# One expert row per token gathered early, and the bias correction accumulated in the transposed sum

## What was changed

- Each token's two rows are ordered by their place in `y_scratch`, which is by expert. The lower one never belongs to the last expert unless the upper one did too. It is gathered for all 16 token tiles into two free slots of the weight ring once all experts but the last have stored their rows. The gates are brought into the same order.
- After the last store only the upper rows are gathered, one gather per token tile, into a ring of eight.
- VectorE adds all 16 lower rows one after another ahead of the loop of the final stage.
- The correction is no longer a matmul of its own with a VectorE addition. It is computed transposed, into the bank of the transposed sum, and `acc` is accumulated onto it by a plain matmul with the identity in place of the transpose instruction.
- Every region of the scratch begins with a zero row, so the constant row of an expert is the first row of its first tile. It is read once the last expert's first tile is stored, all eight by one queue.

```diff
-                for i in range(NT):
-                    if i >= YR:
-                        pool.wait_ge(v_sum, i - YR + 1)
-                    for k in range(2):
-                        pool.indirect_dma_start(
-                            out=y_got[:, i % YR, k, :], out_offset=None, in_=y_dram,
-                            in_offset=bass.IndirectOffsetOnAxis(ap=y_idx[:, k, i:i + 1], axis=0),
-                            bounds_check=(MAXT + 1) * ST - 1, oob_is_err=True).then_inc(d_got[i % YR], 16)
+                pool.wait_ge(a_lower, 1)
+                for i in range(NT):
+                    gather(pool, y_lower[:, i, :], 0, i, d_lower[i // YL])
+                pool.wait_ge(a_stored, 1)
+                for i in range(NT):
+                    if i >= 2 * YR:
+                        pool.wait_ge(v_sum, i - 2 * YR + 1)
+                    gather(pool, upper_slot(i), 1, i, d_got[i % (2 * YR)])
...
                         act.wait_ge(d_y, T * 16 + 16)
+                        if e == E - 1:
+
+                            act.sem_inc(a_lower, 1)
...
+                sp.wait_ge(d_y, first[E - 1] * 16 + 32)
+                for e in range(E):
+                    sp.dma_start(corr_rhs[e:e + 1, :], y_dram[bass.ds(first[e] * ST + ST, 1), :]).then_inc(d_m, 16)
...
+                def gates_by_row():
+
+                    v0, v1 = y_rows[:, 0, :], y_rows[:, 1, :]
+                    vk.inc(dve.tensor_tensor(zz[:, 0, :], v0, v1, ALU.is_lt))
+                    step(dve.tensor_tensor(zz[:, 1, :], v1, v0, ALU.is_lt))
+                    for k in range(2):
+                        vk.inc(dve.tensor_tensor(zz[:, 2, :], gate[:, 0, :], zz[:, k, :], ALU.mult))
+                        step(dve.tensor_tensor(zz[:, 3, :], gate[:, 1, :], zz[:, 1 - k, :], ALU.mult))
+                        step(dve.tensor_tensor(gate_by_row[:, k, :], zz[:, 2, :], zz[:, 3, :], ALU.add))
...
+                for i in range(NT):
+                    dve.wait_ge(d_lower[i // YL], 16 * YL)
+                    step(dve.scalar_tensor_tensor(out=acc[:, i, :], in0=y_lower[:, i, :], scalar=gate_by_row[:, 0, i:i + 1],
+                                                  in1=acc[:, i, :], op0=ALU.mult, op1=ALU.add))
                 for i in range(NT + 2):
                     if i < NT:
 
-                        dve.wait_ge(d_got[i % YR], 32 * (i // YR + 1))
-                        for k in range(2):
-                            step(dve.scalar_tensor_tensor(out=acc[:, i, :], in0=y_got[:, i % YR, k, :], scalar=gate[:, k, i:i + 1],
-                                                          in1=acc[:, i, :], op0=ALU.mult, op1=ALU.add))
-                        dve.wait_ge(e_corr, i + 1)
-                        dve.tensor_tensor(acc[:, i, :], acc[:, i, :], h_bank[0][i % 2][:, 0:L], ALU.add).then_inc(v_sum, 1)
+                        dve.wait_ge(d_got[i % (2 * YR)], 16 * (i // (2 * YR) + 1))
+                        dve.scalar_tensor_tensor(out=acc[:, i, :], in0=upper_slot(i), scalar=gate_by_row[:, 1, i:i + 1],
+                                                 in1=acc[:, i, :], op0=ALU.mult, op1=ALU.add).then_inc(v_sum, 1)
...
-                def corr(i):
-                    if i >= 2:
-                        pe.wait_ge(v_sum, i - 1)
-                    pe.matmul(h_bank[0][i % 2][:, 0:L], gxT[:, i * P:(i + 1) * P], corr_rhs[:], start=True, stop=True).then_inc(e_corr, 1)
+                def sum_T(i, c, part):
+
+                    o = bank[("t0", "t1")[i % 2]][:, c * P:(c + 1) * P]
+                    if part == 0:
+                        return pe.matmul(o, corr_rhs[:, c * P:(c + 1) * P], gxT[:, i * P:(i + 1) * P], start=True, stop=False)
+                    return pe.matmul(o, acc[:, i, c * P:(c + 1) * P], ident[:], start=False, stop=True)
...
-                corr(0)
-                corr(1)
                 for i in range(NT + 1):
                     if i < NT:
-                        pe.wait_ge(v_sum, i + 1)
                         if i >= 2:
                             pe.wait_ge(v_alo, i - 1)
                         for c in range(LC):
-                            mm = pe.transpose(bank[("t0", "t1")[i % 2]][:, c * P:(c + 1) * P], acc[:, i, c * P:(c + 1) * P], ident[:])
+                            sum_T(i, c, 0)
+                            if c == 0:
+                                pe.wait_ge(v_sum, i + 1)
+                            mm = sum_T(i, c, 1)
                         mm.then_inc(e_aT, 1)
-                        if i + 2 < NT:
-                            corr(i + 2)
```

More of the change, by code:

```diff
@@ L55, in adaln_moe_program @@
     ST = 2 * P
-    REGION = NB * SEQ + ST
+    REGION = NB * SEQ + ST + 1
     MAXT = 2 * NB * SEQ // ST + E
@@ L367, in _ @@
                              gh_tok[:, 0, :].unsqueeze(1).to_broadcast([P, (MAXT + 1) * ST // P, L])).then_inc(d_yzero, 16)
+                sp.dma_start(slots_dram.rearrange("(e r) d -> e r d", r=REGION)[:, 0, :], gh_tok[0:E, 0, :]).then_inc(d_yzero, 16)
                 for b in range(NB):
@@ L382, in _ @@
                 sp.wait_ge(d_split, 16 * NHALF)
-                sp.wait_ge(d_yzero, 16)
+                sp.wait_ge(d_yzero, 32)
             @block.gpsimd
@@ L726, in _ @@
                 step(dve.tensor_copy(ident_r[:], ident[:]))
-                step(dve.tensor_scalar(region0[:], iota_e[:, 0:E], float(REGION), None, ALU.mult))
+                step(dve.tensor_scalar(region0[:], iota_e[:, 0:E], float(REGION), 1.0, ALU.mult, ALU.add))
                 split_lo(2)
@@ L796, in _ @@
                         else:
-                            dve.wait_ge(d_yzero, 16)
+                            dve.wait_ge(d_yzero, 32)
                         dve.tensor_tensor(gh_tok[:, t, :], down_bank[t][:, 0:L], down_bias[:], ALU.add).then_inc(v_h, 1)
@@ L1077, in adaln_moe_program @@
             gate = sb("gate", [P, 2, NT])
+            gate_by_row = sb("gate_by_row", [P, 2, NT])
             zz = sb("zz", [P, 4, NT])
@@ L1084, in adaln_moe_program @@
             YR = 4
+            YL = 4
+            assert B0[E - 1] % RING < 8 and NEB % RING <= 8 and NT * L == 2 * 4 * LC * BLK
+            y_lower = ring_late[:, 8 - EARLY:10 - EARLY].bitcast(F32).rearrange("p r w s (i l) -> p (r w s i) l", l=L)
             y_got = ghT[0][:].bitcast(F32).rearrange("p q (r k l) -> p (q r) k l", r=YR // 2, k=2)
@@ L1089, in adaln_moe_program @@
             d_gh, d_out = [sem("d_gh0"), sem("d_gh1")], sem("d_out")
-            d_pad, d_xs, d_y, d_m = sem("d_pad"), sem("d_xs"), sem("d_y"), [sem("d_m0"), sem("d_m1")]
-            d_got = [sem(f"d_got{r}") for r in range(YR)]
+            d_pad, d_xs, d_y, d_m = sem("d_pad"), sem("d_xs"), sem("d_y"), sem("d_m")
+            d_got = [sem(f"d_got{r}") for r in range(2 * YR)]
+            d_lower, a_lower = [sem(f"d_lower{g}") for g in range(NT // YL)], sem("a_lower")
             pk, vk = Sem(sem("pk")), Sem(sem("vk"))
@@ L1100, in adaln_moe_program @@
             e_count, v_count = sem("e_count"), sem("v_count")
-            e_gxT, v_gxT, e_corr, v_sum = sem("e_gxT"), sem("v_gxT"), sem("e_corr"), sem("v_sum")
+            e_gxT, v_gxT, v_sum = sem("e_gxT"), sem("v_gxT"), sem("v_sum")
             e_aT, a_ahi, v_alo, e_up, v_up = sem("e_aT"), sem("a_ahi"), sem("v_alo"), sem("e_up"), sem("v_up")
@@ L1130, in first_tiles @@
                     e = len(first)
-                    first.append(eng.value_load(route_i[0:1, 0, e:e + 1], min_val=e, max_val=MAXT))
+                    first.append(eng.value_load(route_i[0:1, 0, e:e + 1], min_val=e, max_val=MAXT - E + e))
             def rows(dram, first):
@@ L1139, in load_blocks, with upper_slot, gather @@
                     load_slot(eng, ring_slot(k % RING), k, d_we[expert_of(k)])
[L1141 to L1146, removed]
+            def upper_slot(i):
+                return y_got[:, i % (2 * YR) // 2, i % 2, :]
+            def gather(pool, to, k, i, done):
+                pool.indirect_dma_start(
+                    out=to, out_offset=None, in_=y_dram,
+                    in_offset=bass.IndirectOffsetOnAxis(ap=y_idx[:, k, i:i + 1], axis=0),
+                    bounds_check=(MAXT + 1) * ST - 1, oob_is_err=True).then_inc(done, 16)
             block = ph.enter_context(nc.Block())
@@ L1169, in _ @@
                 for e in range(E):
-                    r = sp.value_load(route_i[0:1, 1, e:e + 1], min_val=e * REGION, max_val=(e + 1) * REGION - ST)
+                    r = sp.value_load(route_i[0:1, 1, e:e + 1], min_val=e * REGION + 1, max_val=(e + 1) * REGION - ST)
                     sp.dma_start(rows(slots_dram, r), y_slots[:]).then_inc(d_pad, 16)
@@ L1173, in _ @@
                 first_tiles(sp, first, E)
-                image_row = [sp.value_load(route_i[0:1, 2, e:e + 1], min_val=ST, max_val=(MAXT + 1) * ST - 1) for e in range(0, E, 2)]
                 sp.wait_ge(d_pad, 16 * E)
@@ L1184, in _ @@
                 sp.dma_start(x_slots[:], rows(slots_dram, 0)).then_inc(d_xs, 16)
```

(37 more changed lines are left out.)

## The program it belongs to

```python
for k in range(TOP_K):
    mask = jax.nn.one_hot(topi[..., k], E, dtype=h.dtype)
    acc = jnp.zeros_like(h)
    for e, (w1, b1, w2, b2) in enumerate(expert_params):
        hm = h * mask[..., e:e + 1]
        acc = acc + (_gelu(_gelu(hm) @ w1 + b1) @ w2 + b2)
    out = out + acc * gate[..., k:k + 1]
out = out + 0.1 * (_gelu(_gelu(h) @ shared_w1 + shared_b1) @ shared_w2 + shared_b2)
out = out @ up_w + up_b
out = out + (_gelu(x) @ core_w + core_b)
```

## Where the time went without the edit

| | us |
|---|---|
| median of 3 runs | 864.15 (857.6 to 867.06) |
| the profiled execution's own time | 857.51 |
| its span | 855.6 |
| TensorE busy | 765.8 (89%) |
| VectorE busy | 562.0 (66%) |
| ScalarE busy | 410.0 (48%) |
| GpSimd busy | 166.6 (19%) |

### Profiler output for the unedited kernel

How to read it: one execution, slowest core, us unless ns; L and a number is a source line. 1 busy time by engine, 2 the same in 40 slices (tenths; PEclk the granted TensorE clock), 3 DMA queues, 4 the chain that set the end, 5 groups by cost and what they waited for, 6 DMA issues and landing times. The chain is left out here.

```text
span 855.6 us, 14896 instructions
## 1 busy us (share of the span) xinstructions
PE 765.8 (89%) x5393; PEld 691.0 (81%) x5393; DVE 562.0 (66%) x1309; ACT 410.0 (48%) x740; POOL 166.6 (19%) x165
## 2 busy tenths in 40 slices
PE   7669999999899999999999998986779989999697
PEld 7448898888888888888988987875669879999464
DVE  3777758858857866866876875747535435545487
ACT  3584465465365465565465464443434434444111
POOL 0404003033122122132121220014000100000374
PEclk9979999999999999999999998997979989999799
DMA  7449103413312312322321326107925732111154
GB/s 276 171 155 355 50 13 111 142 46 111 111 62 105 121 73 87 111 99 86 113 99 62 117 94 234 75 25 259 381 86 210 267 113 64 50 48 49 55 185 166
DMA packets 49421, 107.75 MB, mean 126 GB/s; under 512 B 5433, under 2 KB 25290, under 8 KB 46546
## 3 DMA queue, kind: packets, MB, share of 16 engines
q1 hardware_dynamic: 38266, 76.28, 25.4%
q0 software_dynamic: 5376, 25.17, 8.0%
q10 hardware_dynamic: 5720, 5.51, 1.9%
HBM read 59.23 MB, written 47.71 MB: 125 GB/s over the span
## 5 line engine op out<-in xcount | busy, mean ns | idle before, releaser
L926 PE MATMUL ps_pv<-v_rows,att 128*128 128x96 f32 x1024 | 134.9, 277 | 8.8 <-ACT att L515 8.2
L926 PEld LDWEIGHTS ps_pv<-v_rows,att 128*128 128x128 f32 x1024 | 126.8, 194 | 13.0 <-ACT att L515 7.4
L697 DVE TENSOR_REDUCE rowmax<-ps_s 128x2 f32<-128x512 f32 x128 | 87.9, 688 | 35.6 <-PE ps_s L881 35.4
L515 ACT ACTIVATE att<-ps_a 128x512 f32<-128x512 f32 x128 | 75.2, 593 | 55.8 <-PE ps_a L906 55.7
L814 PE MATMUL ps_mm<-early,xt_hi 128*128 128x512 f32 x180 | 82.0, 456 | 16.3 <-DVE xt_lo L631 12.2
L433 POOL TENSOR_TENSOR sq<-qkraw 128x512 f32<-128x512 f32 x32 | 35.0, 1095 | 270.9 <-ACT qkraw L493 270.7
L1292 DVE CAST hid_hi<-hid_f 128x256 fp32r<-128x256 f32 x118 | 34.5, 293 | 67.7 <-ACT hid_f L1221 66.5
L816 PE MATMUL ps_mm<-early,xt_lo 128*128 128x512 f32 x180 | 72.1, 401 | 0.0
L815 PE MATMUL ps_mm<-early,xt_hi 128*128 128x512 f32 x180 | 72.0, 400 | 0.0
L157 POOL DMA_INDIRECT slots_scratch<-gh_tok,slot_idx x32 | 42.1, 1316 | 150.3 <-DVE slot_idx L149 143.0
L906 PE MATMUL ps_a<-stacks 100*128 100x256 f32 x256 | 58.7, 311 | 1.5 <-DVE stacks L758 1.1
(11 more groups left out here) (298 smaller groups left out, 2032.2 us busy)
## 6 DMA issues: line engine op xcount, KB each, us to landing
split_scratch<-half_split SPq DMA_DIRECT2D x44, 512.0 KB, 2.9
half_src<-in_e_w SPq DMA_DIRECT2D x40, 256.0 KB, 3.2
ring_late<-split_scratch POOLq DMA_DIRECT2D x8, 1024.0 KB, 12.2
early<-split_scratch POOLq DMA_DIRECT2D x7, 1024.0 KB, 5.5
y_scratch<-gh_tok SPq DMA_DIRECT2D x1, 6400.0 KB, 22.3
early<-split_scratch SPq DMA_DIRECT2D x6, 1024.0 KB, 11.6
y_scratch<-y_slots ACTq DMA_DIRECT2D x21, 256.0 KB, 2.2
gh_tok<-slots_scratch SPq DMA_DIRECT2D x21, 256.0 KB, 2.6
```

The lines of the kernel that those rows point to most:

```text
L515: act.activation(att[:, h % 4, :], b_a[h % 2][:], ACT.Exp).then_inc(a_exp, 1)
L697: dve.tensor_reduce(rowmax[:, (h // HG) % 2, :, h % HG], b_s[h % 2][:].rearrange("p (t k) -> p t k", t=TB), AX.X, ALU.max).then_inc(v_max, 1)
L926: mm = pe.matmul(b_pv[:, o:o + PVW], att[:, h % 4, k * SEQ + t * P:k * SEQ + (t + 1) * P], v_rows[:, k, h * VW:h * VW + PVW], start=k == 0 ...
```

## Measured

Change in run time: +1.3%.

The changed kernel takes 873.14 us (median of 9 runs, 869.12 to 880.51), the kernel before 864.15 us (9 runs). The ratio is 1.0127, with a 95% interval of 1.0083 to 1.0171. It is not the quotient of the two medians, which is 1.0104: the medians are 9.0 us apart, the means of the same runs (863.13 and 874.10 us) 11.0 us, and the means give 1.0127. The profiled execution of the changed kernel took 877.66 us with a span of 875.6 us, 20 us more than that of the kernel before. That difference overstates the change: 857.51 us is as short as the shortest of the runs before (857.6 us), 877.66 us the second longest after. 9.0 us of it lie ahead of the final stage, which starts at 797.36 us in one trace and at 806.40 us in the other.

The account below looks back on a forecast made before the run. TensorE was taken to pace every final-stage tile at about 2.65 us: from 815.7, thirteen periods reach about 850.2 against 849.1, plus 0.7 for the last tile's matmuls, about +1.8 us. Predicted 865.5 us, between 858 and 870.

Parts of the forecast that it names:

- the sum of the forecast: Final stage: last transposed sum at about 850.2 us, before 849.1, its own matmuls 0.7 more; about +1.8 us.
- The pace: Final stage: TensorE paces every tile after the change, at about 2.65 us.
- The price of the matmuls: Transposed sum: four plain float32 matmuls per tile at 0.22 to 0.28 us, about 1.0 us with a 0.1 gap.
- The sixteen serial additions: VectorE ahead of the final loop: about 0.5 us each, some 8 us, first sum about 1 us later.
- The hidden gathers: Sixteen lower gathers leave the path behind the last expert; their gain is eaten by TensorE's new work and VectorE's additions.
- The other way: Final stage: four matmuls cost no more than the old pair, 2.43 us a tile, end about 1 us earlier, near 863.

## Review

### Why the prediction was wrong

The forecast was 865.5 us with a range up to 870, and no change as the likeliest case. Measured were 873.14 us. The final stage, counted here in the profiles from the end of the last expert's matmuls to the end of the kernel, went from 58.24 to 69.20 us, where the sum of the forecast had it 1.8 us longer.

**The main cause is the price of the transposed sum on TensorE.** Four plain float32 matmuls of 128 columns cost 0.415 us each, 1.66 us per token tile, where the transposes (0.22) and the separate correction (0.62) took 0.84 us. TensorE was the pace of the stage already from the third to the ninth tile, at 2.45 us each; the gathers paced the seven behind at 2.74 us. Now a tile takes 3.05 us in place of 2.62 on average. With the old correction put back and all else of the change kept, the stage falls from 69.2 to 56.5 us and the kernel is level with the one before (ratio 0.9983, interval 0.995 to 1.0016); with the new correction alone in the kernel before it is 0.7% slower.

The 9.2 us of the stage that the forecast missed lie in four places, rounded here to a tenth. The third tile's sum started 1.7 us later after the stage's start than before, and not 0.5 (1.2 us). From the third to the fourth tile it took 5.32 us at the lower clock, and not 2.65 (2.7 us). The twelve tiles behind that took 3.05 us each, and not 2.65 (4.9 us). The end behind the last sum grew by 1.2 us and not by 0.7 (0.5 us).

- *The pace.* I said that TensorE paces every tile after the change. That was right: from the fourth tile on it is busy for all of 36.70 us, and its period is the same with 16 gathers behind the last store (3.05 us) as with 32 (3.06 us).
- *The price of the matmuls: the step that failed.* I had taken 0.22 to 0.28 us for each of the four matmuls, about 1.0 us with a gap of 0.1, and from that a period of 2.65 us. Measured were 0.415 us each and 1.66 us for the four. No row stood behind the estimate: halving the correction's 0.62 us with its columns would already have given 0.31 us, and the cost does not halve. A plain float32 matmul stands in the profile as two records. One over 256 columns took 0.31 us (the correction before, 0.62 for two) and one over 128 columns 0.207 us. Halving the columns saves 0.10 us, and on a straight line through these two widths another 0.10 us does not depend on them. A transpose instruction is one record, 0.11 us for the same 128 x 128 block, and 3.8 times cheaper than the plain matmul with the identity that replaced it. The Trainium skill, in the page "TensorE: Matmul & The Clock Gate" under "Terms", gives transpose mode as four times faster for float32, and this case agrees with 3.8. A short contraction made nothing cheaper either: the correction with 17 rows costs 0.41 us, the identity matmul with 128 rows 0.42 us.
- *The sixteen serial additions.* I said about 8 us, and a first sum some 1 us later. They took 8.3 us, and the first tile came 1.1 us later than before, counted from the stage's start. The size was right, but I had judged them against the kernel before only. Against what the hidden gathers would have allowed they cost 4.6 us: with the additions moved into the loop the first tile starts 7.3 us after the stage's start and not 11.9, and the kernel is 0.7% slower than before in place of 1.3%.
- *The clock.* The sum had no term for it. In the changed kernel TensorE was at the lower level, 1.2 GHz (granted clock 0.50), for 12.7 us after the first matmul that needed the sum, against 7.2 us before. So the way from the first to the fourth tile took 12.95 us and not 9.56. With the old correction back and the additions still ahead of the loop it was 8.99 us, and with the additions in the loop and the new correction 13.08 us. Part of the difference is the price of the four matmuls, 0.72 us each at the lower level. The rest is how long that level held. There is one profile of each kernel, so whether this goes with the kernel or changes from run to run is not known.
- *The hidden gathers.* I said that they hide behind the last expert, and they did, 31 us ahead of the first upper one. I also said that their gain would be eaten, and it was. With the old correction and the additions in the loop a gain shows: 855.19 us, ratio 0.9914, and a stage of 54.47 us, 3.8 us shorter than before. 1.1 us of these 3.8 us are not the gathers': the change also took four register loads and a small activation of ScalarE off the way from the last store to the first gather (4.98 us before, 3.86 us after).
- *The other way.* That the four matmuls cost no more than the old pair was the condition of the faster case. It did not hold.
- *The sum.* 1.8 us on top of 864.15 give 865.95 us, and the forecast says 865.5; this changes nothing of the outcome.

The weight loads of two such matmuls in the changed kernel, 17*128 for the correction and 128*128 for the identity matmul (PEld, start, length, a pair of records each):

```profile
831.24 0.29 PEld L1531 LDWEIGHTS ps_t<-ghT_f,corr_rhs 17*128 17x128 f32 x2 [0.52 <-issue]
831.66 0.30 PEld L1532 LDWEIGHTS ps_t<-ident,acc 128*128 128x128 f32 x2
```

The Trainium skill, in the page "TensorE: Matmul & The Clock Gate" under "LDWEIGHTS (loading the stationary operand)", says that a 32-row weight load takes as long as one of 128 rows. The trace agrees, with 0.29 us for the pair of 17 rows and 0.30 us for that of 128.

The profile's other 9.0 us, ahead of the final stage, are not the change's in the main. The kernel with only the correction put back has them as well, 12.0 us in its profile, and is no slower than the kernel before.

### What to carry to other kernels

Before a transpose instruction is replaced by a plain float32 matmul with the identity, so that something can be accumulated with it, price both from rows of the same number of columns. Here the fold saved one VectorE addition per tile, 0.43 us on an engine that was nearly full (13.83 of 14.70 us busy) but not the pace, and doubled the time of this step on the engine that set the pace. Price a narrower matmul by two widths and not by one, since part of each matmul stays. A dearer step costs least where something else holds the pace: with the 32 late gathers the new correction lengthened the stage by 7.3 us, with the early ones by 12.7 us. And when work is made early in order to shorten a wait, look at what else then fills that wait: here sixteen additions took the place of the gathers.

### What was not expected of the hardware

TensorE's lower clock level held for very different times after the first tile of the stage, from the first matmul on `acc` to the rise of the granted clock: 7.0 us with the correction put back, 7.2 in the kernel before, 7.9 with the new correction alone, 11.5 with the correction put back and the additions in the loop, 12.7 in the changed kernel and 13.8 with only the additions moved into the loop. From the second tile on TensorE was busy with gaps of under 1 us in all of them. Counted from the fall of the granted clock to its rise, the six agree better: 13.6 to 13.7 us in four of them, 17.1 us with only the additions moved and 20.5 us in the changed kernel. In all six the clock fell while TensorE was idle ahead of the first sum: in the kernel before at 801.7 us, within a wait of 5.11 us, and in the changed kernel at 810.6 us, within the one of 8.24 us. What sets these lengths was not tested. A tile at the lower level took 5.32 us in the changed kernel and 3.05 us at the full one, so 5.5 us more of that level cost an estimated 2.3 us, and a profile of such a stage should be read by its parts. The rise in the changed kernel, in stretches of half a microsecond (the third number from the end is the granted clock):

```profile
830.30:830.80 0.50, 0.50 (x2) 0.33 (x1) 0.00 (x0) 0.00 (x0) 0.00 (x0) 0.50 0.00 0
830.80:831.30 0.50, 0.50 (x3) 0.06 (x1) 0.00 (x0) 0.00 (x0) 0.00 (x0) 0.76 0.00 0
831.30:831.80 0.50, 0.50 (x4) 0.38 (x4) 0.45 (x1) 0.00 (x0) 0.00 (x0) 1.00 0.00 0
```

Also unexpected was how far the start of the final stage moved between profiles, from 797.36 to 809.33 us. The medians show no trace of it, and scatter between runs is as large: the 31 runs of the kernel before alone lie between 854.18 and 865.61 us, with a mean granted clock of 0.968 in the shortest and of 0.951 to 0.957 in the ten longest.
